# A cross network's leftover rows: from distance 16 to the squares, made by ScalarE

## What was changed

The rows left over are now the 32 squares (distance 0), and the four chunks hold distances 1 to 16. ScalarE makes the squares from `xT`, right after it has copied `xrows`, in three instructions: two for the upper 64 lanes (rounded and full) and one, rounded, for the lower 64. VectorE's product for the tail, ScalarE's two casts of it, the loads of `shifted_tail` (64 KB in four transfers for each tile) and the fifth rotated copy of each of the first two tiles go. The loads of `shifted` begin one field later, and the weights of layer 0 are laid out to match. Two waits for `s_tail_high` are new, one of TensorE before it turns x again and one of VectorE before a tile's first item.

```diff
             def load_shifted(t):
...
-                                 bass.AP(x.tensor, x.offset + GROUP * j * COLS,
+                                 bass.AP(x.tensor, x.offset + (GROUP * j + 1) * COLS,
                                          [[COLS, FIELDS], [1, GROUP * COLS]])
                                  ).then_inc(s_shifted, 16)
-                for j in range(GROUP):
-                    sp.dma_start(shifted_tail[FIELDS * j:FIELDS * (j + 1), :],
-                                 x[FIELDS // 2:XROWS, :]).then_inc(s_shifted_tail, 16)
...
-        first_shifted = [[y1, y2[0], y2[1], h1, h0[1]], [y2[1], h1, h0[1], y2[0], y2[0]]]
-        FIRST_ORDER = [GROUP, 0, 1, 2, 3]
+        first_shifted = [[y1, y2[0], y2[1], h1], [y2[1], h1, h0[1], y2[0]]]
+        FIRST_ORDER = [0, 1, 2, 3]
...
                     pe.wait_ge(s_xrows, number(t))
                     pe.wait_ge(s_made[WHOLE], plan.entry(after(t, -2), LAST0) + 1)
+
+                    pe.wait_ge(s_tail_high, number(t))
...
                 act.copy(xrows[:, :], xT[0:XROWS, :]).then_inc(s_xrows, 1)
 
+                act.wait_ge(s_tail_low, number(t))
+                act.activation(tail_high[HALF:P, :], xT[HALF:P, :], ACT.Square)
+                act.activation(tail[HALF:P, :], xT[HALF:P, :], ACT.Square)
+                act.activation(tail[0:HALF, :].bitcast(F32R), xT[0:HALF, :], ACT.Square).then_inc(s_tail_high, 1)
+
...
                 for item in items:
-                    if item == TAIL:
-                        act.wait_ge(s_tail, number(s) + 2)
-
-                        act.wait_ge(s_tail_low, number(s) + 1)
-                        act.copy(tail[0:HALF, :].bitcast(F32R), tail[0:HALF, :])
-                        act.copy(tail_high[HALF:P, :], tail[HALF:P, :]).then_inc(s_tail_high, 1)
-                    elif plan.kind(s, item) != WHOLE:
+                    if item != TAIL and plan.kind(s, item) != WHOLE:
                         split_high(s, item)
...
-            act.wait_ge(s_tail, 1)
             act.wait_ge(s_made[WHOLE], GROUP // ITEM)
             take_first(1)
...
                 if item == (0, 0):
                     dve.wait_ge(s_xT, number(t) + 1)
-                if item == TAIL:
-                    if not isinstance(t[0], int) or number(t) > 1:
-                        dve.wait_ge(s_shifted_tail, 16 * GROUP * (number(t) - 1))
-
-                    dve.wait_ge(s_tail_low, number(t))
-                    dve.tensor_tensor(tail[:, :], shifted_tail[:, :], xT[:, :], ALU.mult).then_inc(s_tail, 1)
-                    return
+
+                    dve.wait_ge(s_tail_high, number(t) + 1)
```

More of the change, by code:

```diff
@@ L232, in dlrm_tower @@
         shifted, shifted_at = sb_at("shifted", [P, GROUP, COLS])
-        shifted_tail, shifted_tail_at = sb_at("shifted_tail", [P, COLS])
+        _, spare_at = sb_at("spare", [P, COLS])
         spread, spread_at = zip(*[sb_at(f"spread{p}", [P, CHUNKS, COLS]) for p in range(2)])
@@ L264, in dlrm_tower @@
         z_high = [[over("z_high00", [P, TOP1], F32R, tail_at), over("z_high01", [P, TOP1], F32R, tail_high_at)],
-                  [over("z_high10", [P, TOP1], F32R, tail_parts_at), over("z_high11", [P, TOP1], F32R, shifted_tail_at)]]
+                  [over("z_high10", [P, TOP1], F32R, tail_parts_at), over("z_high11", [P, TOP1], F32R, spare_at)]]
         WT = [P, 2 * TOP1]
@@ L321, in dlrm_tower @@
         s_shifted = sem("s_shifted")
-        s_shifted_tail = sem("s_shifted_tail")
         s_spread = [[sem(f"s_spread{p}{g}") for g in range(GROUPS)] for p in range(2)]
@@ L328, in dlrm_tower @@
         s_used = [sem(f"s_used{kind}") for kind in (WHOLE, *SPLIT)]
-        s_tail = sem("s_tail")
         s_tail_high = sem("s_tail_high")
@@ L363, in dlrm_tower @@
         unwrapped = [flat(spread[1][:, n:n + 1, :])[:, 0:QUAD * XROWS] for n in FIRST_AT]
-        rotated = [[spread[1][:, n + 1 + c, :] for c in range(GROUP + 1)] for n in FIRST_AT]
-        first_shifted = [[y1, y2[0], y2[1], h1, h0[1]], [y2[1], h1, h0[1], y2[0], y2[0]]]
-        FIRST_ORDER = [GROUP, 0, 1, 2, 3]
+        rotated = [[spread[1][:, n + 1 + c, :] for c in range(GROUP)] for n in FIRST_AT]
+        first_shifted = [[y1, y2[0], y2[1], h1], [y2[1], h1, h0[1], y2[0]]]
+        FIRST_ORDER = [0, 1, 2, 3]
         y_rows = [acc_kept, acc_last]
@@ L706, in _ @@
             for n, c in enumerate(FIRST_ORDER):
-                pe.wait_ge(s_first_rows, len(FIRST_ORDER) + (1 if c == 3 else 0))
+                pe.wait_ge(s_first_rows, len(FIRST_ORDER))
                 turn_rotated(1, n, c)
@@ L959, in take_first @@
                     act.wait_ge(s_first, len(FIRST_ORDER) * t + n + 1)
-                    act.copy(shifted_tail[:, :] if c == GROUP else shifted[:, c, :], first_shifted[t][c][:, :]).then_inc(
+                    act.copy(shifted[:, c, :], first_shifted[t][c][:, :]).then_inc(
                         s_first_rows, 1)
@@ L1003, in _ @@
             H = FIELDS // 2
-            for a in range(GROUP):
+            for a in reversed(range(GROUP)):
                 dve.tensor_copy(w0_dist[:, P * a:P * (a + 1)].rearrange("p (j f) -> p j f", f=FIELDS),
-                                bass.AP(w0_wide.tensor, w0_wide.offset + a,
+                                bass.AP(w0_wide.tensor, w0_wide.offset + a + 1,
                                         [list(w0_wide.ap[0]), [GROUP, GROUP], [2 * FIELDS + 1, FIELDS]])).then_inc(s_sym, 1)
             dve.wait_ge(s_sym, 3)
-            dve.tensor_copy(w0_dist[:, 0:FIELDS], diagonal(w0_raw, FIELDS, 0, FIELDS)).then_inc(s_sym, 1)
-            dve.tensor_copy(w0_dist[:, FIELDS * H:FIELDS * H + H],
+            dve.tensor_copy(w0_dist[:, FIELDS * H:FIELDS * (H + 1)],
+                            diagonal(w0_raw, FIELDS, 0, FIELDS)).then_inc(s_sym, 1)
+            dve.tensor_copy(w0_dist[:, FIELDS * (H - 1):FIELDS * (H - 1) + H],
                             diagonal(w0_raw, FIELDS, H, H)).then_inc(s_sym, 1)
-            dve.tensor_copy(w0_dist[:, FIELDS * H + H:FIELDS * (H + 1)],
+            dve.tensor_copy(w0_dist[:, FIELDS * (H - 1) + H:FIELDS * H],
                             diagonal(w0_raw, FIELDS, H * FIELDS, H)).then_inc(s_sym, 1)
@@ L1078, in rotate @@
                     dve.tensor_copy(rotated[t][c].rearrange("p (e a f) -> p e a f", a=GROUP, f=FIELDS),
-                                    bass.AP(unwrapped[t].tensor, unwrapped[t].offset + (c if c < GROUP else FIELDS // 2),
-                                            [list(unwrapped[t].ap[0]), [XROWS, QUAD],
-                                             [GROUP if c < GROUP else 0, GROUP], [1, FIELDS]])).then_inc(s_rotated, 1)
+                                    bass.AP(unwrapped[t].tensor, unwrapped[t].offset + c + 1,
+                                            [list(unwrapped[t].ap[0]), [XROWS, QUAD], [GROUP, GROUP], [1, FIELDS]])).then_inc(s_rotated, 1)
             def multiply(s, item):
@@ L1087, in multiply @@
                 if isinstance(s[0], int) and number(s) < 1 and layer == 0:
-                    dve.wait_ge(s_first_rows, len(FIRST_ORDER) * number(t) + {TAIL: 1, (0, 0): 3, (0, 1): 5}[item])
+                    dve.wait_ge(s_first_rows, len(FIRST_ORDER) * number(t) + {(0, 0): 2, (0, 1): 4}[item])
                 elif item == (0, 0):
@@ L1208, in slot @@
                 for item in items:
-                    mine = item != TAIL and plan.kind(s, item) == BY_DVE
+                    if item == TAIL:
+                        continue
+                    mine = plan.kind(s, item) == BY_DVE
                     multiply(s, item)
```

## What the kernel has to compute

```python
e = jnp.stack([tbl_0[ids[:, 0]], ..., tbl_31[ids[:, 31]]], axis=1)   # (1024, 32, 16)
x0, h, xs = e, e, []
for i in range(3):                        # W0: 128 x 1024; W1, W2: 128 x 2048
    z = (x0[:, :, None, :] * h[:, None, :, :]).reshape(B, F * G, E)
    y = jax.nn.relu(jnp.einsum('oc,bce->boe', Ws[i], z) + bs[i][None, :, None])
    if i != 2:
        x_keep, h = y[:, :64, :], y[:, 64:, :]
    else:
        x_keep, h = y, y
    xs.append(x_keep)
z = jnp.sum(jnp.concatenate(xs, axis=1), axis=2)           # (1024, 256)
h = jnp.concatenate([z, dense_ctx], axis=1)
h = jnp.maximum(h @ W_top1 + b_top1, 0.0)
h = jnp.maximum(h @ W_top2 + b_top2, 0.0)
y = h @ W_top3
```

## The kernel as it stood

| what | value |
|---|---|
| time, median of 3 runs | 1050.86 us (1050.23 to 1051.23) |
| span of the profiled execution | 1048.4 us |
| TensorE matmul busy | 1008.3 us (96%) |
| VectorE busy | 826.9 us (79%) |
| GpSimd busy | 815.7 us (78%) |
| ScalarE busy | 476.5 us (45%) |
| moved by DMA | 184.15 MB, mean 176 GB/s |
| GpSimd idle before its split of the tail (L522, x32) | 21.1 us in all |

### One profiled run, no edit

The page is one execution under the profiler, slowest core; times in us unless marked ns, Lnnn a source line. Parts: engine busy times, 40 slices in busy tenths (PEclk is TensorE's granted clock), DMA queues, the critical chain, the costliest instruction groups (busy, mean ns, idle before and its releaser), DMA issues.

```text
span 1048.4 us, 11722 instructions
## 1 busy us (share of the span) xinstructions
PE 1008.3 (96%) x3269; PEld 589.9 (56%) x3269; DVE 826.9 (79%) x757; ACT 476.5 (45%) x600; POOL 815.7 (78%) x524
## 2 busy tenths in 40 slices
PE   3788999999999999999999999999999999999988
PEld 3744555555555555555555555555555555555555
DVE  4466777898788977898789977897889977788882
ACT  2143544444444544444544544444444544443443
POOL 7658789887998789887989799887989765556640
PEclk9998999999999999999999999999999999999999
DMA  7099999888998888889998889888998888889000
GB/s 160 10 208 220 204 197 198 191 193 187 211 202 189 192 186 190 192 188 191 199 207 185 196 186 191 190 190 189 197 205 187 195 188 190 183 189 227 21 1 1
DMA packets 48629, 184.15 MB, mean 176 GB/s; under 512 B 17442, under 2 KB 22050, under 8 KB 28132
## 3 DMA queue, kind: packets, MB, share of 16 engines
q1 hardware_dynamic: 40420, 181.83, 79.1%
q0 software_dynamic: 8192, 2.11, 1.9%
HBM read 180.75 MB, written 3.15 MB: 175 GB/s over the span
## 4 chain that ended last, share of the span: by engine, by line
POOL 45%; PE 25%; issue 16%; DMA 7%; DVE 3%; ACT 2%; POOLq 0%; SPq 0%; ACTq 0%; DVEq 0%
POOL low L514 25%; POOL looked_up L504 17%; PE y L643 15%; PE y L651 6%; DMA looked_up<-in_tbl,ids_now 4%; PE y L666 3%; POOL tail_parts L522 2%; DVE unsplit L1117 1%; DMA spread<-xcols 1%; DMA xcols<-xrows 1%; DVE prod L1117 1%; DMA shifted<-xcols 1%; ACT emb L828 0%; ACT tail_high L888 0%; ACT tail L887 0%
## 5 line engine op out<-in xcount | busy, mean ns | idle before, releaser
L514 POOL TENSOR_TENSOR low<-unsplit,high 128x1024 fp32r<-128x1024 f32 x221 | 524.7, 2389 | 104.8 <-ACT high L864 103.2
L643 PE MATMUL y<-prod,w1T 128*128 128x512 f32 x1024 | 478.4, 595 | 2.5 <-ACT kept L856 2.1
L1117 DVE TENSOR_TENSOR prod<-spread,h 128x1024 f32<-128x1024 f32 x288 | 348.9, 1215 | 118.0 <-PE y L643 102.3
L864 ACT CAST high<-unsplit 128x1024 fp32r<-128x1024 f32 x224 | 234.0, 1045 | 238.0 <-DVE unsplit L1117 237.6
L1117 DVE TENSOR_TENSOR unsplit<-spread,h 128x1024 f32<-128x1024 f32 x224 | 271.9, 1214 | 46.1 <-ACT h L850 46.0
L504 POOL DMA_INDIRECT looked_up<-in_tbl,ids_now x256 | 248.4, 970 | 67.2 <-issue 57.5
L643 PEld LDWEIGHTS y<-prod,w1T 128*128 128x128 f32 x1024 | 192.8, 191 | 162.2 <-issue 140.0
L651 PE MATMUL y<-high,w2T_high 128*128 128x512 f32 x448 | 226.9, 506 | 4.3 <-ACT high L864 4.3
L666 PE MATMUL y<-low,w2T_high 128*128 128x512 f32 x448 | 202.5, 533 | 5.0 <-POOL low L514 4.7
L850 ACT ACTIVATE h<-y,bias 64x512 f32<-64x512 f32 x128 | 83.3, 651 | 210.9 <-PE y L643 210.1
L651 PE MATMUL y<-high,w2T_low 128*128 128x512 f32 x448 | 177.8, 397 | 0.0
(11 more groups left out here) (119 smaller groups left out, 468.9 us busy)
## 6 DMA issues: line engine op xcount, KB each, us to landing
spread<-xcols SPq DMA_DIRECT2D x128, 1024.0 KB, 9.1
shifted<-xcols SPq DMA_DIRECT2D x120, 256.0 KB
shifted_tail<-xcols SPq DMA_DIRECT2D x120, 64.0 KB
looked_up<-in_tbl,ids_now POOLq DMA_INDIRECT x256
xcols<-xrows SPq DMA_DIRECT2D x32, 96.0 KB, 2.0
spread<-in_L_rec_W SPq DMA_DIRECT2D x3, 512.0 KB, 7.2
spread<-in_L_rec_W SPq DMA_DIRECT2D x1, 1024.0 KB, 11.4
wt<-in_W_top SPq DMA_DIRECT2D x2, 512.0 KB, 8.3
```

What stands on the lines that cost most here:

```text
L514: pool.tensor_tensor(low[kind][r][:, :, :], unsplit[kind][r][:, :, :], high[kind][r][:, :, :].bitcast(F32), ALU.subtract).then_inc(s_low[k ...
L643: last = pe.matmul(y[:, :], w, z[:, c, :], start=(n == 0 and c == 0), stop=(item in (LAST0, LAST1) and c == ITEM - 1))
L864: act.copy(high[kind][r][:, :, :], unsplit[kind][r][:, :, :]).then_inc(s_high[kind], 1)
L1117: dve.tensor_tensor(z, x[:, ITEM * n:ITEM * (n + 1), :], b[:, :].unsqueeze(1).to_broadcast([P, ITEM, COLS]), ALU.mult).then_inc(s_made[kin ...
```

## Timing with the edit

Run time stayed within half a per cent, down by 0.28%.

The changed kernel takes 1047.82 us (median of 10 runs, 1046.10 to 1048.57); the kernel before, timed beside it, takes 1050.92 us (1049.13 to 1052.27). The ratio is 0.9972, 95% interval 0.9963 to 0.9982: faster by 2.9 to 3.1 us, 0.28%. The profiled execution's span is 1045.5 us against 1048.4.

The account below looks back on a forecast made before the run. TensorE was taken to bound the middle, which with the end gives nothing; at the start 2.8 us of stall and 1.6 us of clock make 4.4 us, plus a few tenths: 1046.3 us, range 1043.8 to 1050.0 us.

Parts of the forecast that it names:

- the start: First tiles: leftover rows ready sooner, so GpSimd's split, lookups and low part come earlier; 4.4 us plus a few tenths.
- Nothing from the middle: Middle: TensorE, busy 762.84 of 764.00 us, keeps its instructions and order, so savings elsewhere lie beside the path; no gain.
- The stall of 2.83 us at 93.27 us: Second tile: TensorE waits for GpSimd's first low part; with that part begun near 85 us, these 2.83 us go.
- its lost clock: TensorE after the stall at 93.27 us: clock 0.89 against 1.00; about 1.6 us regained (11% of 15 us).
- the term of 4.4 us: Start of the kernel: 2.8 us of stall plus 1.6 us of clock, just admitted by the next limit.
- the next limit: Product at 96.96 us that waits for a spread transfer and is multiplied at 101.69; said to just admit the 4.4 us.
- 3.5 us of slack: Between the product at 96.96 us and its multiplication at 101.69 us: some 3.5 us of room for the start's gain.
- 1.2 us more from fewer transfers: Product at 96.96 us: 1.2 us more slack, as 256 KB of shifted tail no longer precede its spread transfer (225 GB/s).
- a few tenths from the shorter first tiles: Start of the kernel: shorter first tiles give a few tenths of a us on top of 4.4 us.
- The strongest way to the other side: Squares delay GpSimd and TensorE about 0.1 us in each of 32 tiles: about 1054 us; slower by over 0.2%: 0.06.

## Review

### Why the prediction was right, and why its sum was not

The time was forecast at 1046.3 us in a range of 1043.8 to 1050.0 us, faster by over 0.2% with a chance of 0.76; 1047.82 us was measured, faster by 0.28% (0.18 to 0.37%). Direction and range held. The account of where the time would come from did not: the start was to give all of it and the middle nothing, and it was mostly the other way round. That the two misses nearly cancelled is luck.

**The main cause.** ScalarE rounded the tail only after a copy that, once in each block of four tiles, waits for the block's last lookup to land. GpSimd stood 2.14 us at its split for that, lost the slack ahead of its following low parts, and TensorE's tile interval, 29.32 us otherwise, grew to 29.43 to 30.68 us at each block. The squares are made a slot earlier and so no longer stand behind that copy: 29.39 to 29.43 us each time, 1.9 us in all between the sixth and the last turn of x (764.66 to 762.77 us). That the order on ScalarE is the main cause is shown by changing only this order in the kernel before, with the tail's product, its casts and its transfers kept: 1048.02 against 1050.52 us, ratio 0.9980 (0.9972 to 0.9989), against 0.9972 for the whole change. How the cost spreads over executions is less clear. Of the 1.9 us in the one trace, about 1.1 us go with a single lookup that began late when no slack was left. A second trace with the old order took 763.27 us there, 0.5 us more than the changed kernel. Where waits of GpSimd at a block's start stayed at or under 1.89 us they cost nothing; at 1.97 to 2.28 us they cost up to 0.3 us each.

**"Nothing from the middle" was the first step that failed.** It was argued that TensorE was busy 762.84 us of 764.00 us there. The 1.16 us left over were over a third of the gain to be explained, and read as a mean over 26 tiles they looked like nothing. By TensorE's turns the loss was larger still, 1.9 us, and it stands in one tile of each four.

**The stall of 2.83 us at 93.27 us.** It was forecast that the squares free GpSimd about 6 us earlier, that the first low part begins near 85 us, and that the stall and its lost clock go. They went, though GpSimd's split of the second tile came only 3.6 us earlier (64.85 instead of 68.46 us) and the low part began at 87.2 us. TensorE was busy 15.00 of 15.00 us from 90 to 105 us at a granted clock of 1.00, where it had been 0.89. In that tile the term of 4.4 us was paid out: from the third turn of x to the fourth it took 31.01 us instead of 35.53. What failed was to count it in full towards the end. From the first copy of looked-up rows to the sixth turn the changed kernel is 0.7 us quicker, as the first tile took 2.9 us more and the tile behind the stall 1.3 us more. With only GpSimd's lookups moved early in the kernel before, the stall went as well and the time stayed, 1050.43 us against 1050.99 us, ratio 1.0000 (0.9991 to 1.0009).

**Where the gain went behind the stall.** The prediction looked for the next limit at the right product, the one at 96.96 us that waits for a spread transfer, and counted 3.5 us of slack up to its own matmul at 101.69 us and 1.2 us more from fewer transfers. Both were wrong. The product began at 97.60 us, not earlier. And what hangs on it is not its own matmul alone: the next low part of GpSimd began 4.65 us after this product in the kernel before, in the changed one, and in the one with the lookups early, and GpSimd then worked without a wait for another engine until the low part that TensorE needs in the next tile. That low part had 1.97 us of slack in the kernel before. TensorE waited 1.01 us for it in the changed kernel and 1.33 us with the lookups early, and the turn interval rose from 29.32 to 30.60 and 32.02 us. With the lookups early some 1.2 us of that interval come later in the tile, where VectorE waits 5.55 us for the transfer of `shifted` (4.69 us in the changed kernel, 2.80 us before); that this wait causes them is not shown. The reverse agrees: with GpSimd held back in the changed kernel a stall of 4.82 us cost 1.4 us by the medians (1049.21 us), and the interval behind it was 29.31 us.

**The fewer transfers.** They were given 1.2 us of room at the start and nothing in the middle. With the 64 KB transfers put back the middle took the same 762.8 us in the one trace, and the time rose from 1047.82 to 1049.07 us. The two intervals (0.9963 to 0.9982 and 0.9972 to 0.9990) overlap, so a cost of the transfers is likely and not shown. That they hold up the product is not borne out: it began 50.17 us after the first copy of rows with them and 50.32 us without.

**The squares on ScalarE.** In the middle they fit, as forecast: they took 0.58 to 0.59 us each, and ScalarE's idle time before the next h fell from 3.24 to 1.54 us. At the start the forecast of "a few tenths from the shorter first tiles" had the wrong sign. The squares stand before the first shifted copies, which began at 52.65 us instead of 51.14 us, and TensorE stood 2.93 us instead of 1.27 us before its first product. Without the first tile's squares the kernel took 1046.98 us; this 0.8 us lies within the spread. The strongest way to the other side named this mechanism, as 0.1 us in each of 32 tiles; in the middle nothing of it is seen. Its sum did not hold either: 3.2 us are less than the 4.4 us that the start was to give, so 1054 us followed only with the gain left out.

That VectorE must let the squares finish before it reads `xT`, the same bank, is a wait written into the kernel. The Trainium skill, PSUM — Partial Sum Buffer, section "PSUM bank collisions raise a hardware error", says why: two engines may not touch one bank in the same quadrant at once, reads included. The wait itself is in this case's kernel; no run here shows what a collision does.

### What to carry to other kernels

When TensorE is 99.8% busy, lay a ruler through it, the time from one repeated instruction to the next, before the rest is called nothing: idle time that is periodic points at a wait in another engine's queue, here one that fell due once in four tiles. An engine that works in order passes the wait of one instruction on to all that stand behind it, so what others need soonest goes ahead of what waits for a transfer; one line of order brought about two thirds of what this change did. And a stall taken away early in a run is worth what the next limits leave of it: follow the path for a whole tile beyond it, through every engine that hangs on the next late transfer, before its length goes into the sum.

### What was not expected of the hardware

TensorE's clock in the warm-up differed from one execution to the next. The warm-up turns that TensorE makes before the first tile (`xT<-ident`) ran to 48.0 us in the profile of the kernel before, at a mean granted clock of 0.96 from 0 to 47 us, and to 50.0 us in that of the changed kernel, at 0.89; from 47 to 60 us it was 1.00 and 0.87. In the changed kernel TensorE had stood 2.93 us, and its first product took 3.49 us for four instructions instead of 1.96 us. The 0.87 is not one execution's chance: of four traces in which TensorE stood 2.93 us there, three show it, and the four in which it stood 1.23 or 1.27 us show 1.00. Between two kernels with the same squares, one with the lower clock and one without, the first h moved by 2.2 us (13.29 and 11.05 us after the first copy of rows). The Trainium skill, TensorE: Matmul & The Clock Gate, Part 1 (the HAM clock gate), says of the ramp at the start that "it's run-variable", and these traces agree: from 0 to 47 us the mean granted clock lay between 0.89 and 1.00 in the eight traces. Here much of it did not reach the end: those two kernels have spans of 1045.5 and 1045.4 us.

GpSimd's lookups did not always start on time. After a low part the next lookup began 0.16 us later as a rule, and after another lookup 0.30 us. At 730.71 us in the kernel before it was 1.23 us, and at 310.24 us in the changed kernel with its split made to wait 2.15 us, both with no releaser shown. The first of these fell where GpSimd had no slack and its tile took 30.68 us; the second fell elsewhere in a block and its tile took 29.32 us. What held them stays open.
